# Layer-1 tiles turned two to a bank pair, and a new row order of the q and k scratch, in a fused two-layer transformer kernel

## What was changed

Layer 1's normalized tiles are made two at a time into a double `xn`, transposed one after the other into the two banks of one pair, and the pair is freed after the second. The scratch of q and of layer 1's k is laid out as (half, part, place, pair, token): a row is 8 KB in one piece, the write becomes two transfers and the read four, of 32 and 16 rows per half. The weights' columns are reordered on the host to match. The planner's constants are changed, and a piecewise linear offset `EASE` is added to the times at which it wants the attention steps. The diff, cut:

```diff
-Q_PARTS, K_PARTS = (0, 1, 0), (0, 0, 1)
+K_PARTS = (0, 0, 1)
+Q_PIECES, K_PIECES = ((0, 2), (2, 1)), ((1, 2), (0, 1))
...
-TRANSFER = 3.865
+SIGNAL = {'pe': 0.22, 'act': 0.146, 'dve': 0.15, 'pool': 0.051, 'sp': 0.1}
+TRANSFER = 2.699
 HALF_TILE = 0.69
-QK_WRITE, QK_READ = 5.889, 8.0
-O_WRITE, O_READ = 3.872, 6.995
-R_WRITE, R_READ = 4.0, 4.847
+QK_WRITE, QK_READ = 6.809, 8.007
+O_WRITE, O_READ = 4.295, 8.373
...
-EARLY = 3.368
-LATE = 8.865
-LOAD_AHEAD = 29.489
+BIAS_APART = 7.707
+
+
+EARLY = 2.995
+LATE = 8.984
+LOAD_AHEAD = 24.401
...
-VISIT_SPAN = 0.928
-T_LATER = 0.567
-PV_AT = 0.356
-BETWEEN = 2.298
-S_APART, T_APART = 1.795, 1.518
-LN_AT = (0.18, 0.32, 0.6, 0.74)
-X_AT = (12.0, 18.351)
-Q_AT = 2.206
-OCTET_AT = (13.3, 15.8, 17.8, 18.45, 21.84, 23.8, 25.8, 27.8)
+VISIT_SPAN = 0.9
+T_LATER = 1.186
+PV_AT = 0.37
+BETWEEN = 1.481
+S_APART, T_APART = 2.382, 1.5
+LN_AT = (0.31, 0.71)
+X_AT = (12.31, 18.351)
+Q_AT = 2.673
+OCTET_AT = (13.3, 15.79, 17.8, 18.45, 21.91, 24.09, 25.8, 27.85)
 SECOND_OCTET = 66.0
-HOLD = {2: 4.4, 3: 8.3}
-V_AT_STAGE = (13.98, 22.95)
+HOLD = {2: 3.8, 3: 7.8}
+V_AT_STAGE = (13.04, 22.79)
 NEAR = 0.05
+EASE_APART = 2
+EASE = (-0.38, 0.0, 0.0, 0.0, 0.0, -0.06, 0.0, -1.41, 0.0, -0.8, 0.0, 0.0, 0.0, 0.0, 0.0, 0.0, 0.0, 0.4)
...
+    def ln_two(b, first):
+        turns = []
+        for tt in (first, first + 1):
+            i = take("xn")
+            made = place("dve", max(at("stats", 1, b, "x"), after("late", i - 2)), "xn", 1, b, "x", tt, ("late", i), -1)
+            turns.append((made, i, tt))
+        n, free = take_pair("P")
+        for half, (made, i, tt) in enumerate(turns):
+            e = end["late", i] = pe_step(max(made, free), "xtr", 2 * n + half, ("late", i), 1, b, "x", tt)
+            hi = place("act", max(e, after("x_read", b)), "xhi", 2 * n + half, "x", b, tt)
+            done = place("dve", hi, "xlo", 2 * n + half, "x", b, tt)
+            fill_slot(b, 1, "x", 1, done)
+        free_pair(n, done)
+
+    def ln_two_ready(b):
+        ready = max(at("stats", 1, b, "x"), after("late", state["xn"] - 2))
+        if ready == NEVER:
+            return NEVER
+        return max(pair_free(), gap("dve", ready, DVE_US["xn"]) + DVE_US["xn"] + SIGNAL["dve"])
+
+    def w_ln_two(b):
+        w = [(0.1, lambda: at("x_final", 0, b), lambda: ln_stats(1, b))]
+        return w + [(1.0, lambda: ln_two_ready(b), lambda tt=tt: ln_two(b, tt)) for tt in range(0, TT, 2)]
...
-    for first, w in zip(X_AT, (w_ln(1, 0, "x", 0, True), w_ln(1, 1, "x", 1, True))):
-        timed += [(first, step) for step in w[:-TT]]
-        timed += [(first + at, step) for at, step in zip(LN_AT, w[-TT:])]
+    for first, w in zip(X_AT, (w_ln_two(0), w_ln_two(1))):
+        timed += [(first, w[0])]
+        timed += [(first + at, step) for at, step in zip(LN_AT, w[1:])]
...
-        return begin + stage * u
+        at_knot, into = divmod(min(max(u / EASE_APART, 0.0), len(EASE) - 1.001), 1)
+        early, late = EASE[int(at_knot)], EASE[int(at_knot) + 1]
+        return begin + stage * u + early + (late - early) * into
...
-        seen[(what, octet % 2)] = seen.get((what, octet % 2), 0) + 6 * 16
+        seen[(what, octet % 2)] = seen.get((what, octet % 2), 0) + (4 if s[0] == "qkin" else 6) * 16
...
-        xn = sb("xn", [P, D], F32)
+        xn = sb("xn", [P, 2, D], F32)
...
-                    to = qk_scratch[n] if what == "q" or l else k_scratch[b]
                     sp.wait_ge(g_freed, n_g_free[qk_g[n]])
-                    sp.dma_start(to, qk_parts[:, n % 2, :, :].bitcast(F32)).then_inc(qk_out[n % 2], 16)
+                    for half in range(2):
+                        rows = slice(ROW_TILE * half, ROW_TILE * half + ROW_TILE)
+                        if what == "q" or l:
+                            to = qk_scratch[n, half].rearrange("s d p t -> (d p) s t")
+                        else:
+                            to = k_scratch[b, rows]
+                        sp.dma_start(to, qk_parts[rows, n % 2, :, :].bitcast(F32)).then_inc(qk_out[n % 2], 16)
                 elif kind == "qkin":
                     _, n, what, l, b, octet = s
-                    sp.wait_ge(qk_out[n % 2], 16 * (n // 2 + 1))
-                    dst, parts, here = (q_op, Q_PARTS, q_here) if what == "q" else (k_op, K_PARTS, k_here)
+                    sp.wait_ge(qk_out[n % 2], 32 * (n // 2 + 1))
+                    dst, pieces, here = (q_op, Q_PIECES, q_here) if what == "q" else (k_op, K_PIECES, k_here)
                     if octet >= 2:
                         sp.wait_ge(t_made, t_count(2 * octet - 3))
-                    heads = qk_scratch[n].rearrange("(p two d) s t -> two s d p t", two=2, d=HD)
+                    heads = qk_scratch[n].rearrange("two s d p t -> two (s d) p t")
                     for half in range(2):
-                        for g, part in enumerate(parts):
+                        for g, parts in pieces:
                             rows = ROW_TILE * half + g * HD
-                            sp.dma_start(dst[rows:rows + HD, octet % 2, :, :].bitcast(F32), heads[half, part]
-                                         ).then_inc(here[octet % 2], 16)
+                            sp.dma_start(dst[rows:rows + parts * HD, octet % 2, :, :].bitcast(F32),
+                                         heads[half, 0:parts * HD]).then_inc(here[octet % 2], 16)
...
-                    if own < 0 and n >= 2:
-                        dve.wait_ge(work_done, xtr_made[n - 1])
+                    if own < 0 and g[1] >= 2:
+                        dve.wait_ge(work_done, late_made[g[1] - 2])
-                    dst = xn[:, :] if own < 0 else h[:, own, :]
+                    dst = xn[:, g[1] % 2, :] if own < 0 else h[:, own, :]
...
-                    src = h[:, name[1], :] if name[0] == "early" else xn[:, :]
+                    src = h[:, name[1], :] if name[0] == "early" else xn[:, name[1] % 2, :]
...
+def by_rows(w):
+
+    return w.reshape(-1, 4, 4, 2, HD).transpose(0, 1, 3, 4, 2).reshape(w.shape)
...
-        (w["L0_attn_Wq"], wkv[:, :, 0].reshape(D, G * HD), wkv[:, :, 1].reshape(D, G * HD),
+        (by_rows(w["L0_attn_Wq"]), wkv[:, :, 0].reshape(D, G * HD), wkv[:, :, 1].reshape(D, G * HD),
          w["L0_ffn_gate_w"].T, w["L0_ffn_up_w"].T, w["L0_attn_Wo"], w["L0_ffn_down_w"].T),
-        (w["L1_attn_Wq"].T, w["L1_attn_Wk"].T, w["L1_attn_Wv"].T,
+        (by_rows(w["L1_attn_Wq"].T), by_rows(w["L1_attn_Wk"].T), w["L1_attn_Wv"].T,
...
-    qk_scratch = nc.dram_tensor("qk_scratch", (26, P, 2, T), F32).ap()
+    qk_scratch = nc.dram_tensor("qk_scratch", (26, 2, 2, HD, 4, T), F32).ap()
```

More of the change, by code:

```diff
@@ L83, in chunk_table @@
     return {n: i for i, n in enumerate(names)}
-PE_US = {'xtr': 0.75, 'proj': 2.76, 'vtr': 0.982, 'v1': 1.414, 'out': 1.353, 'S': 0.25, 'T': 0.252, 'PV': 2.8, 'busy': 2.5}
+PE_US = {'xtr': 0.75, 'proj': 2.76, 'vtr': 1.2, 'v1': 1.488, 'out': 1.38, 'S': 0.25, 'T': 0.244, 'PV': 2.928, 'busy': 2.5}
 ACT_US = {"whi": 0.53, "root": 1.6, "root2": 1.6, "xhi": 0.55, "qhi": 0.59,
@@ L93 @@
           "recip": 0.45, "norm": 0.75, "hlo": 0.7}
-POOL_US = {'wlo': 1.27, 'xbias': 1.125, 'mask': 0.425}
+POOL_US = {'wlo': 1.269, 'xbias': 1.25, 'mask': 0.431}
 SP_US = {"wload": 0.43, "losave": 0.4, "loback": 0.4, "qkout": 0.4, "qkin": 2.5, "kin": 2.5, "mout": 0.8, "min": 0.8,
@@ L97 @@
 US = {"pe": PE_US, "act": ACT_US, "dve": DVE_US, "pool": POOL_US, "sp": SP_US}
-SIGNAL = {"pe": 0.22, "act": 0.16, "dve": 0.15, "pool": 0.1, "sp": 0.1}
-TRANSFER = 3.865
+SIGNAL = {'pe': 0.22, 'act': 0.146, 'dve': 0.15, 'pool': 0.051, 'sp': 0.1}
+TRANSFER = 2.699
 HALF_TILE = 0.69
-QK_WRITE, QK_READ = 5.889, 8.0
-O_WRITE, O_READ = 3.872, 6.995
-R_WRITE, R_READ = 4.0, 4.847
+QK_WRITE, QK_READ = 6.809, 8.007
+O_WRITE, O_READ = 4.295, 8.373
+R_WRITE, R_READ = 4.0, 5.021
 BIAS_READ = 8.0
-BIAS_APART = 9.804
-EARLY = 3.368
-LATE = 8.865
-LOAD_AHEAD = 29.489
+BIAS_APART = 7.707
+EARLY = 2.995
+LATE = 8.984
+LOAD_AHEAD = 24.401
 TAIL = 37.724
-O_AT = 10.925
+O_AT = 10.411
 QK_AT = 0
-VISIT_SPAN = 0.928
-T_LATER = 0.567
-PV_AT = 0.356
-BETWEEN = 2.298
-S_APART, T_APART = 1.795, 1.518
-LN_AT = (0.18, 0.32, 0.6, 0.74)
-X_AT = (12.0, 18.351)
-Q_AT = 2.206
-OCTET_AT = (13.3, 15.8, 17.8, 18.45, 21.84, 23.8, 25.8, 27.8)
+VISIT_SPAN = 0.9
[7 more added lines that the diff above has]
+OCTET_AT = (13.3, 15.79, 17.8, 18.45, 21.91, 24.09, 25.8, 27.85)
 SECOND_OCTET = 66.0
-HOLD = {2: 4.4, 3: 8.3}
-V_AT_STAGE = (13.98, 22.95)
+HOLD = {2: 3.8, 3: 7.8}
+V_AT_STAGE = (13.04, 22.79)
 NEAR = 0.05
+EASE_APART = 2
+EASE = (-0.38, 0.0, 0.0, 0.0, 0.0, -0.06, 0.0, -1.41, 0.0, -0.8, 0.0, 0.0, 0.0, 0.0, 0.0, 0.0, 0.0, 0.4)
 X_LOADED = (3.5, 9.0)
@@ L881, in two_layers @@
         qk_g = {s[1]: s[2] for s in SE if s[0] == "qhi"}
-        xtr_made = {n_xn[s[2]]: n_made[s[1]] for s in PE if s[0] == "xtr"}
+        late_made = {s[2][1]: n_made[s[1]] for s in PE if s[0] == "xtr" and s[2][0] == "late"}
         x_final = {}
@@ L1165, in _ @@
                     if n >= 2:
```

(13 more changed lines are left out.)

## What the kernel has to compute

```python
xn = _layernorm(x, axis=-1)
x = x + _L0_attn_ref(xn, ...) + _L0_ffn_ref(xn, ...)   # 32 heads of 16, 8 groups of k and v; FFN 1792
xn = _layernorm(x, axis=-1)
x = x + _L1_attn_ref(xn, ...) + _L1_ffn_ref(xn, ...)   # 32 heads of 16; FFN 1376
# attention: softmax(causal(q k^T / 4)) v, then Wo; layer 1 sees x as 32 sequences of 64 only in its
# random generator: the x that comes in is 2 x 512 x 512, so both layers attend over 512 tokens
# FFN: silu(gate) * up, then down
```

## The kernel as it stood

| | |
|---|---|
| median of three runs | 774.65 us |
| the profiled execution | 775.48 us, span 773.4 us |
| VectorE busy | 519.6 us (67%) |
| GpSimd busy | 399.8 us (52%) |
| ScalarE busy | 391.4 us (51%) |
| granted TensorE clock, mean | 0.999 |
| DMA | 113.49 MB, mean 147 GB/s; 71,688 of 71,784 packets under 8 KB |

### One profiled run, no edit

One profiled execution on the slowest core, in us unless ns is written; L12 is line 12 of the kernel. 1 busy time (PEld: TensorE's weight loads), 2 busy tenths in 40 slices (PEclk: granted clock), 3 DMA queues, 4 the chain that ended last, 5 costly groups with the idle time before them and its releaser, 6 DMA issues.

```text
span 773.4 us, 18570 instructions
## 1 busy us (share of the span) xinstructions
PE 751.3 (97%) x7030; PEld 576.4 (75%) x7030; DVE 519.6 (67%) x1546; ACT 391.4 (51%) x589; POOL 399.8 (52%) x548
## 2 busy tenths in 40 slices
PE   8999999999999999999999999999999999999997
PEld 4778878777777777677777776677787777777876
DVE  7748765678886678765686888675666787664324
ACT  3444455466654464555555545454546645544631
POOL 4434455555665554455563644455468654545541
PEclk9999999999999999999999999999999999999999
DMA  7757347373747373645858485867775766733341
GB/s 234 205 171 172 81 144 162 114 160 88 147 126 158 102 159 114 132 136 143 196 126 210 125 130 168 143 190 123 219 127 196 147 190 172 153 111 102 107 114 67
DMA packets 71784, 113.49 MB, mean 147 GB/s; under 512 B 21128, under 2 KB 21128, under 8 KB 71688
## 3 DMA queue, kind: packets, MB, share of 16 engines
q1 hardware_dynamic: 67088, 103.92, 54.9%
q10 hardware_dynamic: 4608, 8.39, 3.0%
HBM read 86.78 MB, written 25.43 MB: 145 GB/s over the span
## 4 chain that ended last, share of the span: by engine, by line
PE 86%; DMA 6%; DVE 3%; ACT 1%; SPq 1%; issue 1%; POOL 0%; DVEq 0%; POOLq 0%; ACTq 0%
PE pair L1424 66%; PE pair L1571 9%; PE pair L1555 5%; PE pair L1537 5%; DMA o_scratch<-o_t 3%; DMA k_op<-qk_scratch 1%; PE pair L1436 1%; DMA q_op<-m_scratch 1%; SPq L990 1%; DVE pair L1367 1%; PE pair L1443 1%; DMA context<-o_scratch 1%; DVE gate L1329 1%; DVE h L1338 1%; ACT gate L1144 0%
## 5 line engine op out<-in xcount | busy, mean ns | idle before, releaser
L1089 POOL TENSOR_TENSOR w_lo<-w_raw,w_hi 128x512 fp32r<-128x512 f32 x201 | 262.2, 1316 | 119.4 <-ACT w_hi L1132 113.4
L1367 DVE CUSTOM_DVE_ANT_0 pair<-pair,causal 128x128 f32<-128x128 f32 (+3 forms) x512 | 237.1, 520 | 83.9 <-PE pair L1537 83.5
L1112 POOL TENSOR_SCALAR_AFFINE_SELECT p<-p 128x256 f32<-128x256 f32 (+1 forms) x320 | 116.1, 386 | 238.8 <-ACT p L1125 238.7
L1125 ACT ACTIVATE p<-pair 128x1024 f32<-128x1024 f32 x160 | 164.1, 1026 | 123.2 <-PE pair L1555 116.5
L1424 PE MATMUL pair<-xt_hi,w_hi 64*128 64x512 f32 x1024 | 205.2, 394 | 5.0 <-DVE h L1338 3.4
L1424 PE MATMUL pair<-xt_lo,w_hi 64*128 64x512 f32 x1024 | 201.9, 388 | 0.0
L1424 PE MATMUL pair<-xt_hi,w_lo 64*128 64x512 f32 x1024 | 201.7, 387 | 0.0
L1132 ACT ACTIVATE w_hi<-w_raw 128x512 fp32r<-128x512 f32 x201 | 119.3, 627 | 33.2 <-PE pair L1424 21.7
L1424 PEld LDWEIGHTS pair<-xt_hi,w_hi 64*128 64x128 f32 x1024 | 97.8, 184 | 28.6 <-DVE h L1338 4.3
L1424 PEld LDWEIGHTS pair<-xt_hi,w_lo 64*128 64x128 f32 x1024 | 97.7, 184 | 19.8
L1424 PEld LDWEIGHTS pair<-xt_lo,w_hi 64*128 64x128 f32 x1024 | 97.9, 185 | 16.5
(11 more groups left out here) (81 smaller groups left out, 652.3 us busy)
## 6 DMA issues: line engine op xcount, KB each, us to landing
w_raw<-weights_in SPq DMA_DIRECT2D x201, 256.0 KB, 3.4
qk_scratch<-qk_parts SPq DMA_DIRECT2D x24, 512.0 KB, 3.8
q_op<-qk_scratch SPq DMA_DIRECT2D x96, 128.0 KB, 4.6
o_scratch<-o_t ACTq DMA_DIRECT2D x32, 256.0 KB, 3.6
k_op<-qk_scratch SPq DMA_DIRECT2D x48, 128.0 KB, 7.2
context<-o_scratch SPq DMA_DIRECT2D x16, 256.0 KB
inverse<-r_scratch SPq DMA_DIRECT2D x16, 256.0 KB
k_op<-k_scratch SPq DMA_DIRECT2D x48, 64.0 KB, 5.0
```

Source lines behind the costliest of these rows:

```text
L1089: pool.tensor_tensor(w_lo[:, c % SPLIT, :], w_raw[:, c % RAW, :], w_hi[:, c % SPLIT, :].bitcast(F32), ALU.subtract).then_inc(split_done, 1)
L1112: pool.affine_select(out=view, in_=view, compare_op=ALU.is_ge, fill=0.0, base=0, pattern=[[0, n], [1, P]] if n == 2 else [[1, P]], channel ...
L1125: act.activation(p32[:, j % PRING:j % PRING + 2, :], pairs[slot_of[n]][:, :, :], ACT.Exp, scale=SCALE).then_inc(exp_done, 1)
L1367: last = dve.tensor_tensor_reduce(out=bank[:, at:at + n], in0=bank[:, at:at + n], in1=causal[:, 512 - n:], scale=1.0, scalar=LOWEST, op0=A ...
```

## A guess before measuring

The prediction took TensorE to bound the kernel, busy 751.3 us of a 773.4 us span. It took 2.5 (turn), 0.5 (scratch) and 0.5 (constants) off 774.65 us, giving 771.2 us, range 767.0 to 775.5.

## Measured

The edit saved 1.0% of the run time.

The changed kernel takes 766.83 us (median of four runs, 766.00 to 767.02) beside 774.77 us (the kernel before, four runs, 773.36 to 775.68): a ratio of 0.9897, interval 0.9880 to 0.9914. That is 7.9 us faster, where 3.5 were forecast; 766.83 lies just under the range of 767.0 to 775.5. The profiled executions took 766.79 us (span 764.7) after and 775.48 (span 773.4) before.

What follows compares the result with a forecast made beforehand.

Steps and rivals of the forecast that it cites:

- That TensorE bounds the kernel and only its idle time and switches can be won: Whole kernel: TensorE busy 751.3 of 773.4 us, arithmetic unchanged, so only 22 us idle and time lost around switches are winnable.
- That the scratch transfers lie off the path most of the time and are worth 0.5 us: Scratch of q and k: transfers mostly off the path, the read of k landing 7.2 us after issue; worth 0.5 us.
- That longer rows and fewer issues bring q and k sooner: Scratch reads: longer rows and four issues instead of six may bring q and k sooner where a score waits; 0.5 us.
- That two tiles per pair win 2.5 us by halved stops and freed pairs: Layer 1's transposes: stops fall from eight to four, about 0.6 us each, and some pairs free sooner; 2.5 us.
- the 0.31 us on exp that the prediction read: Soon after one tile's four transposes, TensorE idles 0.31 us for a pair that exp still holds.
- That the new constants are worth 0.5 us, without a row that carries it,: Planner: the new constants move every step of attention; 0.5 us taken off without a profile row behind it.
- The feared other side: TensorE waits more for pairs, q or k; four phases stall 0.7 us more each: 777.5 us; slower by over 0.3%: 0.16.

## Review

### Why the prediction had the side right and the size wrong

The change made the kernel 7.9 us faster, 774.77 to 766.83. The cause has two halves of nearly equal size, which add up to 7.0 us. The new scratch layout brings 3.3 us alone (774.21 to 770.92), because four reads of 32 and 16 rows instead of six of 16 bring q and k sooner: from the first issue for q to the last landing for k a pair of reads took 12.0 us in the mean instead of 14.0. The turn of two tiles per bank pair and the planner's new constants bring 3.7 us together with the old layout (774.21 to 770.50), and neither brings it alone.

- *That TensorE bounds the kernel and only its idle time and switches can be won* held: the same 7030 matmuls, idle time down from 22.1 to 16.1 us, busy time down by 2.7 us, of which no run shows the reason.
- *That the scratch transfers lie off the path most of the time and are worth 0.5 us* is the step that failed, the term that was mis-sized: it measured 3.3 us. The reads were indeed off the path except at five scores and transposed scores, where TensorE stood still 0.19, 1.17, 1.20, 0.18 and 0.92 us; with the layout alone changed, all of it was gone but 0.15 us at the last. The profile before showed every one of them, but put three of them down to a maximum or to the rows of maxima, and they were not added up for the forecast. The same page had DMA at 6% of the chain that ended last. The median from issue to landing of a read of k, 7.2 us and after it 6.9 and 7.4 for the two sizes, said nothing of this.
- *That longer rows and fewer issues bring q and k sooner* was right in that they come sooner, but of the two reasons that it named neither carries it as stated. With the new layout but six reads of 8 KB rows the kernel took 775.40 us beside 774.98; with four reads in 2 KB pieces, which hold the queue nearly as long as six, it took 772.17. In a window of 12 us round one pair of reads the DMA engines were busy throughout and moved 192 to 195 GB/s with transfers of 32 and 16 rows, 157 to 158 with 16 rows only. Whether the rows of a transfer or the number of transfers makes this difference stays open.
- The Trainium skill, "SBUF — State Buffer", section "Door 1: The DMA port swizzle", says that a transfer's bandwidth depends on how many of 16 ports its partitions reach: partitions 0 to 15 reach four and 0 to 31 reach eight, with 104 and 189 GB/s measured at 1 MiB. The trace agrees in direction, 157 to 195 GB/s, but these are rates of all transfers in the window; no run here shows the ports themselves.
- *That two tiles per pair win 2.5 us by halved stops and freed pairs* gave the turn what it doesn't bring alone. The stops are real: behind five of eight single turns TensorE stood still 0.83 to 0.89 us for a pair that VectorE's FFN product still held (the 0.31 us on exp that the prediction read was a shorter one), and behind the four double turns only 0.39 us, three times. TensorE's idle time between 280 and 500 us fell from 7.2 to 2.2 us, and to 2.7 with the old layout. But with the turn alone the kernel took 775.56 us beside 774.21, since in the second batch VectorE delivered `xn` 2.93 us late. With the turn's new times too it took 773.69 beside 774.98.
- *That the new constants are worth 0.5 us, without a row that carries it,* missed that the constants and the turn hang together: with single tiles, at offsets chosen for that run, the constants cost 14 us (788.47), with the turn in pairs both bring 3.7. Turn and constants were put at 3.0 us together, close to what they measured, but by a sum of two parts that do not add; that the figure came close is luck. The offset `EASE` is no part of it: 766.89 us without it. Which of the other constants matter stays open.
- The feared other side, longer waits for pairs, q and k, came true only with the constants alone: 4.7 us of waits for k in scores, 1.3 before.

### What to carry to other kernels

On a bound engine, add up every stop at the first instruction that uses a transfer, whatever the wait is said to be for: five such stops of 0.2 to 1.2 us were 3.7 us here, and speeding up the transfer took all but 0.15 of them. Where transfers keep the DMA engines busy and the rate stays low, try fewer transfers of more rows before longer rows. And where a planner's constants order the work, a structural change is not to be priced, nor tested, apart from the constants made for it.

### What the runs showed that was not expected

Transfers into 16 partitions each kept the DMA engines as busy as others and moved less: 157 to 158 GB/s in a window with only such reads of the scratch, whatever the length of their pieces, and 192 to 195 with reads into 32 and 16, which are also fewer, four instead of six.

A single stop can cost more than its length. With the turn of two tiles alone, TensorE's idle time of 2.93 us before 482.30 us was followed by a lower granted clock, and the turn at 482.30 took 0.90 us where the one at 478.74 took 0.63. Windows of that kernel:

```profile
480.00:484.00 4.00, 1.70 (x10) 0.81 0.23 69
484.00:486.00 2.00, 2.00 (x12) 0.52 0.43 150
```

A mean of 0.81 says that a part of these 4 us ran at the lower of the clock's two levels, 1.2 GHz, and the rest at 2.4; 0.52 is the lower level nearly throughout. The eight transposes of the next turn, at 484.38, took 1.82 us there, where the changed kernel's eight take 1.09 at a clock of 1.00. Between 280 and 700 us the longest stop of the changed kernel is 0.8 us, and the granted clock stays at 1.00.

The length of a stop does not settle it. With the turn of two tiles at its new times and the rest of the kernel as before, a stop of 1.85 us before 309.59 left the clock at 1.00 (309 to 313 us). With the old layout put back into the changed kernel, the longest stop between 40 and 46 us was 0.94 us, and the clock was 0.50 from 46 to 48; the changed kernel has the same stop, and a clock of 1.00 over its first 60 us.
